# Cross-attention by FFT-style products plus a low-rank FFN: the weights' spectrum from sums and differences of lag pairs, plain fp32 products, and another order of stages

### Which function is being tuned?

```python
x = x + autocorrelation(layernorm(x), ctx, ctx)
    # corr = ifft(fft(q) * conj(fft(k))).real along the positions, per channel
    # w, idx = top_k(corr over the 128 lags, 9); w = softmax(w)
    # out[pos] = sum_i w_i * v[min(idx_i + pos, 127)]
xn = layernorm(x)
scores = 8 * softmax(xn @ Wr.T + br)             # 8 heads
x = x + 2 * einsum("bshr,hor,bsh->bso", xn @ A.T, B, scores)   # rank 16 per head
```

### What was edited?

The plain matrix products take the place of the split ones, and all splitting (matrices, context, WT, FFN's B, z) goes. For W's spectrum GpSimd now adds and subtracts the two halves of the lags (CR and CI deliver the second half in turned order), so that the cosine part needs 64 rows and the sine part the other 64. W and the spectrum products on VectorE are each done in wider instructions. The FFN copy goes first in ScalarE's slot, its exponentials go ahead of the copy of xT; TensorE's slot begins with `low` and `ffn_half`. The first loads, the first group's moments and the preparation of A and B are placed differently.

```diff
             def spectrum_of_W(g):
-                w_halves = [m[:, :] for m in WThl]
-                wait(pe, g_WTlo, g + 1)
-                wait(pe, v_PW, 4 * g)
...
-                split_product(pWr[:, :], MS["WR"], w_halves).then_inc(t_Wr, 1)
-                split_product(pWi[:, :], MS["WI"], w_halves).then_inc(t_Wi, 1)
+                wait(pe, a_WT, g + 1)
+                wait(pe, v_PW, 2 * g)
...
+                mm(pWr[:, :], M["SA"][0:64, :], WT[0:64, :], start=True, stop=True).then_inc(t_Wr, 1)
+                mm(pWi[:, :], M["SA"][64:128, :], WT[64:128, :], start=True, stop=True).then_inc(t_Wi, 1)
             def context(n, k, done):
-                split_product(pU[:, :], MS[k], [m[:, :] for m in Chl[n % 2]]).then_inc(done, 1)
+                mm(pU[:, :], M[k], CTX[n // 2 % CTXS][:, cols[n % 2]], start=True, stop=True).then_inc(done, 1)
             def ffn_half(f):
...
-                split_product(pO[:, :], [m[:, :] for m in zThl], [m[:, cols[f % 2]] for m in BThl]).then_inc(t_F, 1)
+                mm(pO[:, :], zT[:, :], BT[:, cols[f % 2]], start=True, stop=True).then_inc(t_F, 1)
```

```diff
 # TensorE, one slot; before: z, W^T, inverse, spectrum, spectrum of W, UR, x^T, UI, low (odd), ffn, correlation, low (even)
-                n, g, h, y, f = s + 1, s - 2, s - 3, s - 5, s - 6
+                n, g, h, l, e, f = s + 1, s - 2, s - 3, s - 4, s - 4, s - 6
+                if there(l):
+                    low(l)
+                if there(f):
+                    ffn_half(f)
                 if there(g):
                     transposed_W(g)
+                if there(s):
+                    spectrum(s)
                 if there(h):
                     inverse(h)
-                if there(s):
-                    spectrum(s)
                 if there(g):
                     spectrum_of_W(g)
...                                            # UR, x^T, UI as before
-                if h % 2 == 1 and there(h):
-                    low(h)
-                if there(f):
-                    ffn_half(f)
                 if there(s):
                     correlation(s)
-                if h % 2 == 0 and there(h):
-                    low(h)
+                if e % 2 == 1 and there(e):
+                    transposed_z(e)
```

```diff
 # ScalarE
+                if there(f) and f // 2 < BY_POOL:
...
+                    act.activation(ffn[:, cols[f % 2]], pO[:, :], ACT.Copy, scale=rs2l[f // 2 % 2][:, :]).then_inc(a_F, 1)
                 if there(g):
                     wait(act, t_WT, g + 1)
-                    act.copy(WThl[0][:, :], pU[:, :]).then_inc(a_WThi, 1)
                     act.copy(WT[:, :], pU[:, :]).then_inc(a_WT, 1)
...
-                if there(h):
-                    wait(act, t_XT, h + 1)
-                    act.copy(xT[h % 2][:, :], pO[:, :]).then_inc(a_XT, 1)
                 if there(c):
                     wait(act, v_shift, c + 1)
                     for k in range(NT):
                         last = act.activation(corr[k], corr[k], ACT.Exp, bias=shift[c % 2][:, k:k + 1])
-                        if k % 2:
-                            last.then_inc(a_E, 1)
+                    last.then_inc(a_E, 1)
+                if there(h):
+                    wait(act, t_XT, h + 1)
+                    act.copy(xT[h % 2][:, :], pO[:, :]).then_inc(a_XT, 1)
 # GpSimd, behind QK; the subtractions for WTlo, Clo and BTlo go
+                if there(c):
+                    for p, op in enumerate((ALU.add, ALU.subtract)):
+                        wait(pool, v_W, c + 1)
+                        wait(pool, t_WT, c - 1)
+                        pool.tensor_tensor(SA[c % 2][:, :, 64 * p:64 * p + 64], W[:, :, 0:64], W[:, :, 64:128],
+                                           op).then_inc(g_SA, 1)
 # VectorE; shift now stands ahead of both products with K (P), W ahead of the spectrum products
-                    for b in range(2):
-                        wait(dve, a_E, 2 * c + b + 1)
-                        dve.scalar_tensor_tensor(W[c % 2][:, 2 * b:2 * b + 2, :], left2[:, 2 * b:2 * b + 2, :], NEG,
-                                                 pC[b][:, 0:2, :], ALU.is_equal, ALU.mult).then_inc(v_W, 1)
+                    wait(dve, a_E, c + 1)
+                    dve.scalar_tensor_tensor(W[:, :, :].rearrange("p (b t) l -> p b t l", b=2),
+                                             left2[:, :, :].rearrange("p (b t) l -> p b t l", b=2), NEG,
+                                             pC01[:, :, 0:2, :], ALU.is_equal, ALU.mult).then_inc(v_W, 1)
...
+                if p == 0:
+                    dve.tensor_tensor(PW[:, 0:2, :], pW[:, :, :], U[r][:, :, :], ALU.mult).then_inc(v_PW, 1)
+                else:
+                    dve.tensor_tensor(PW[:, 2:4, :], pW[:, :, :], U[r][:, ::-1, :], ALU.mult).then_inc(v_PW, 1)
```

```diff
 # loads and preparation
-            sp.dma_start(X[:, 0:D], x[0]).then_inc(d_x[0], 16)
-            sp.dma_start(M_sb[:, 0:SW], mats[:, 0:SW]).then_inc(d_mat, 16)
             sp.dma_start(CTX[0][:, cols[0]], ctx[0][:, cols[0]]).then_inc(d_first, 16)
+            sp.dma_start(M_sb[:, 0:SW], mats[:, 0:SW]).then_inc(d_mat, 16)
+            sp.dma_start(X[:, 0:D], x[0]).then_inc(d_x[0], 16)
...
 # TensorE: A's transposes from slot 0 to 1, its mean to 2, B's transposes from slot 1 to 4
-                if s == 0:
-                    weights_A()
-                if s == 1:
-                    weights_B()
...
+                if s == 1:
+                    weights_A()
+                if s == 2:
+                    mean_of_A()
+                if s == 4:
+                    weights_B(0)
+                    weights_B(1)
 # VectorE: moments of the first x by bn_stats; the splitting of the matrices goes
-                dve.tensor_copy(Mhl[0][:, :], M_sb[:, to_split]).then_inc(v_Mhi, 1)
...
+                for p in range(2):
+                    dve.bn_stats(x_parts[:, p, :], X[:, cols[p]]).then_inc(v_parts, 1)
```

More of the change, by code:

```diff
@@ L27 @@
 WARM_UP = 2
+CTXS = 3
 DIRECT = 3
-SETS = ["UR", "UI", "WR", "WI", "FQ", "DR", "DI", "CR", "CI", "I"]
-SPLIT = SETS[:4]
+SETS = ["UR", "UI", "FQ", "CR", "CI", "SA", "DR", "DI", "I"]
+FIRST = 3
 def dft_matrices():
     n = np.arange(L)
-    even = np.outer(np.arange(1, 64), n) * (2 * np.pi / L)
-    odd = np.outer(2 * np.arange(64) + 1, n) * (np.pi / L)
+    m = n - (L - 1) / 2
+    even = np.outer(np.arange(1, 64), m) * (2 * np.pi / L)
+    odd = np.outer(2 * np.arange(64) + 1, m) * (np.pi / L)
     alt, one, zero = ((-1.0) ** n)[None], np.ones((1, L)), np.zeros((1, L))
@@ L52, in dft_matrices @@
     WI = np.concatenate([zero, -np.sin(even), sin_odd])
-    CR = np.concatenate([alt, 2 * np.cos(even)] * 2) / L
-    CI = np.concatenate([zero, 2 * np.sin(even)] * 2) / L
+    SA = np.concatenate([WR[:, 0:64].T, WI[:, 0:64].T])
+    lags = np.concatenate([n[:64], n[:63:-1]])
+    turn = np.outer(np.arange(1, 64), lags) * (2 * np.pi / L)
+    CR = np.concatenate([((-1.0) ** lags)[None], 2 * np.cos(turn)] * 2) / L
+    CI = np.concatenate([zero, 2 * np.sin(turn)] * 2) / L
     turns = np.concatenate([2 * np.arange(64), 2 * np.arange(64) + 1])[:, None] * (np.pi / L)
@@ L77, in build @@
         M = {k: M_sb[:, i * L:(i + 1) * L] for i, k in enumerate(SETS)}
-        Mhl = [sb(f"M{p}", [128, len(SPLIT) * L], FP32R) for p in ("hi", "lo")]
-        MS = {k: [m[:, i * L:(i + 1) * L] for m in Mhl] for i, k in enumerate(SPLIT)}
         X = sb("X", [128, NSEQ * D])
-        CTX = [sb(f"CTX{i}", [128, D]) for i in range(2)]
-        Chl = [[sb(f"C{p}{i}", [128, GW], FP32R) for p in ("hi", "lo")] for i in range(2)]
+        CTX = [sb(f"CTX{i}", [128, D]) for i in range(CTXS)]
         q = [sb(f"q{i}", [128, GW]) for i in range(2)]
-        UR = [sb(f"UR{i}", [128, GW]) for i in range(RING)]
-        UI = [sb(f"UI{i}", [128, GW]) for i in range(RING)]
+        U = [sb(f"U{i}", [128, 2, GW]) for i in range(RING)]
+        UR, UI = ([u[:, p, :] for u in U] for p in range(2))
         KQ = [sb(f"KQ{i}", [128, 3, HALF]) for i in range(2)]
@@ L90, in build @@
         left2 = sb("left2", [128, NT, L])
-        W = [sb(f"W{i}", [128, NT, L]) for i in range(2)]
+        W = sb("W", [128, NT, L])
+        SA = [sb(f"SA{i}", [128, NT, L]) for i in range(2)]
         top = sb("top", [128, NT, 16])
@@ L98, in build @@
         WT = sb("WT", [128, GW])
-        WThl = [sb(f"WT{p}", [128, GW], FP32R) for p in ("hi", "lo")]
         PW = sb("PW", [128, 4, GW])
@@ L105, in build @@
         ffn = sb("ffn", [128, D])
-        BT = ffn
-        BThl = [sb(f"BT{p}", [128, D], FP32R) for p in ("hi", "lo")]
+        BT = sb("BT", [128, D])
         pw = PW[:, :, :].rearrange("p (a b) c -> p a (b c)", a=2)
         A_sb, W_sb = pw[:, 0, :], pw[0:HEADS, 1, :]
-        B_sb = x2[0][:, :].rearrange("p (h c r) -> p h c r", h=HEADS, r=RANK)
-        B_by = x2[1][:, :].rearrange("p (c h r) -> p c h r", h=HEADS, r=RANK)
+        B_sb = sb("B_sb", [128, HEADS, DC, RANK])
+        B_by = sb("B_by", [128, DC, HEADS, RANK])
```

(153 more changed lines are left out.)

126 lines of the change are left out of this document (33 added, 93 removed).

### Where does the old version spend its time?

The page is one execution under the profiler, slowest core; times in us unless marked ns, Lnnn a source line. Parts: engine busy times, 40 slices in busy tenths (PEclk is TensorE's granted clock), DMA queues, the critical chain, the costliest instruction groups (busy, mean ns, idle before and its releaser), DMA issues.

```text
span 396.3 us, 6968 instructions
## 1 busy us (share of the span) xinstructions
PE 342.7 (86%) x1948; PEld 223.6 (56%) x1948; DVE 314.1 (79%) x1211; ACT 253.3 (64%) x594; POOL 275.6 (70%) x338
## 2 busy tenths in 40 slices
PE   3728668889999999999999999999999999997764
PEld 1416445546576666666666666565756666665442
DVE  1023787798989989899999999989899998999543
ACT  3244665766776768687777767777767676554420
POOL 1213286767888788888888888888887888767430
PEclk9557699999999999999999999999999999999996
DMA  6463242233335353534334242435353313130202
GB/s 228 101 204 93 63 125 53 66 86 93 93 89 141 94 147 94 146 95 127 115 80 153 59 139 84 137 86 146 91 142 90 94 42 94 42 93 1 81 26 106
DMA packets 23557, 40.00 MB, mean 101 GB/s; under 512 B 3128, under 2 KB 16440, under 8 KB 23520
## 3 DMA queue, kind: packets, MB, share of 16 engines
q1 hardware_dynamic: 23520, 39.57, 35.0%
HBM read 18.58 MB, written 8.39 MB: 68 GB/s over the span
## 4 chain that ended last, share of the span: by engine, by line
PE 40%; ACT 18%; DVE 17%; POOL 11%; issue 8%; DMA 4%; SPq 1%; DVEq 0%; POOLq 0%
PE pO L330 7%; PE pL L368 6%; PE pC L310 5%; POOL WTlo L604 5%; PE pQ L298 4%; DMA CTX<-in_ctx 4%; DVE W L769 4%; DVE PW L675 4%; ACT squares L466 3%; DVE P L682 3%; PE pU L178 3%; ACT UR L528 3%; POOL RI L589 3%; ACT ffn L549 2%; PE pU L180 2%
## 5 line engine op out<-in xcount | busy, mean ns | idle before, releaser
L589 POOL TENSOR_TENSOR RI<-PW 128x512 f32<-128x512 f32 x64 | 81.0, 1276 | 35.2 <-DVE PW L675 35.2
L330 PE MATMUL pO<-RI,M_sb 128*128 128x512 f32 x128 | 64.8, 608 | 5.0 <-POOL RI L589 2.3
L604 POOL TENSOR_TENSOR WTlo<-WT,WThi 128x512 fp32r<-128x512 f32 x32 | 40.8, 1275 | 28.0 <-ACT WT L505 28.0
L617 POOL TENSOR_TENSOR Clo<-CTX,Chi 128x512 fp32r<-128x512 f32 x32 | 41.3, 1289 | 21.9 <-ACT Chi L482 21.9
L178 PE MATMUL pU<-Chi,Mhi 128*128 128x512 f32 x64 | 30.1, 470 | 23.3 <-ACT UR L528 21.4
L682 DVE TENSOR_TENSOR P<-pQ,KQ 128x512 f32<-128x512 f32 x64 | 43.1, 681 | 2.4 <-DMA KQ<-UI 2.2
L769 DVE SCALAR_TENSOR_TENSOR W<-left,pC 128x256 f32<-128x256 f32 x64 | 26.8, 421 | 17.7 <-ACT pC L537 17.4
L368 PE MATMUL pL<-ABT,xT 128*128 128x136 f32 x256 | 36.6, 286 | 1.3 <-ACT xT L532 1.3
L310 PE MATMUL pC<-M_sb,QKR 64*128 64x128 f32 x256 | 29.9, 305 | 8.4 <-DVE W L769 8.4
L537 ACT ACTIVATE pC<-pC,shift 128x128 f32<-128x128 f32 x128 | 36.2, 360 | 0.0
L298 PE MATMUL pQ<-q,M_sb 128*64 128x256 f32 x256 | 35.9, 402 | 0.0
(11 more groups left out here) (119 smaller groups left out, 897.8 us busy)
## 6 DMA issues: line engine op xcount, KB each, us to landing
X<-in_x SPq DMA_DIRECT2D x16, 512.0 KB, 4.3
KQ<-UI SPq DMA_DIRECT2D x64, 128.0 KB, 2.4
CTX<-in_ctx SPq DMA_DIRECT2D x15, 512.0 KB, 3.6
out<-X SPq DMA_DIRECT2D x13, 512.0 KB, 5.0
KQ<-UR SPq DMA_DIRECT2D x64, 64.0 KB, 2.0
out<-X SPq DMA_DIRECT2D x6, 256.0 KB, 2.0
M_sb<-in_mats SPq DMA_DIRECT2D x2, 320.0 KB, 4.9
CTX<-in_ctx SPq DMA_DIRECT2D x2, 256.0 KB, 5.9
```

What stands on the lines that cost most here:

```text
L330: last = mm(pO[:, :], M[k], RI[p][:, :], start=(p == 0), stop=(p == 1))
L589: pool.tensor_tensor(RI[p][:, :], PW[:, 2 * p, :], PW[:, 2 * p + 1, :], (ALU.add, ALU.subtract)[p]).then_inc(g_RI, 1)
L604: pool.tensor_tensor(lo[:, :], WT[:, :], hi[:, :].bitcast(FP32), ALU.subtract).then_inc(g_WTlo, 1)
L617: pool.tensor_tensor(lo[:, :], CTX[m // 2 % 2][:, cols[m % 2]], hi[:, :].bitcast(FP32), ALU.subtract).then_inc(c_Clo, 1)
```

### How long did it take before?

| | before |
|---|---|
| median of the runs | 395.78 us |
| the profiled execution: own time / span | 398.14 us / 396.3 us |
| TensorE (PE) busy | 342.7 us, 86% |
| VectorE (DVE) busy | 314.1 us, 79% |
| GpSimd (POOL) busy | 275.6 us, 70% |
| ScalarE (ACT) busy | 253.3 us, 64% |
| 150 to 200 us: PE, DVE, POOL, ACT busy of 50 us | 47.62, 45.84, 41.26, 37.70 us |
| W select and multiply (L769), 128x256, two per group | 421 ns each, 17.4 us idle in all before them for ACT's exponentials (L537) |
| spectrum products on DVE (L675), 128x512, four per group, 150 to 250 us | 676 to 684 ns each |
| low part of WT (L604) and of the context (L617) on POOL, one per group | 1275 and 1289 ns each |
| high part of WT (L504) and of the context (L482) on ACT, one per group, 150 to 250 us | 579 and 640 ns each |
| QK sum on POOL (L637), 128x256 | 737 ns |
| one of the three products of a split product, as it stands in the chain of waits | 0.23 us |
| copy of UR on ACT (L528), in the chain of waits | 0.59 us |

### What did the forecast say?

The prediction took a loop through TensorE, ScalarE and VectorE to bound the slot: 10.8 us against 10.49 over some 29 slots, +9 us, less 8 us at the start, gives 397 us; 8 times in 10 between 380 and 412.

### Did it help?

The edit cost 5.6% of the run time.

| | before | after |
|---|---|---|
| median of the runs | 395.43 us | 417.79 us (417.18 to 418.31) |
| ratio, 95% interval | | 1.0558 (1.0512 to 1.0604): slower |
| span of the profiled execution | 396.3 us | 415.6 us |
| last correlation (TensorE) starts at | 360.23 us | 377.35 us |

What follows compares the result with a forecast made beforehand.

Steps and rivals of the forecast that it cites:

- the loop through TensorE, ScalarE and VectorE: Steady part: correlation after W is read from pC, TensorE down to UR, ScalarE's copy and exponentials, next W; sets the slot.
- correlation with low and z: First TensorE terms of the loop after the change: correlation 1.16 us and low 1.0 us; no term for z.
- hand-overs: Term of the loop for passing work from one engine to the next, put at 0.2 us.
- the start: Before the steady part: without splitting matrices and awaiting A and B in slots 0 and 1, 8 us less.
- the new loop: Steady slot after the change, low and FFN inside it every time: 10.8 us against 10.49, +9 us over some 29 slots.
- TensorE's work: Per slot: context and FFN lose 0.5 us, W's two overlapping products win 0.1 to 0.5 back, so it stays.
- the strongest slower way: W's two products run one after the other and gaps between stages stay: slot 11.1 us, kernel 409 us.

### Why was the prediction wrong?

**The main cause.** With FFN and low first in TensorE's slot, the way from one W to the next leads through everything that TensorE does down to UR, then through ScalarE's copy of UR, the exponentials and W itself. This circle takes 11.26 us per group of channels where before a group took 10.47, and over the 27 groups of the steady part that is 21.4 us, more than the whole difference of 19.3 us between the spans of the two profiled executions; the rest of the kernel gave 2 us back. Exchanging the exponentials and the copy of UR on ScalarE, which opens the circle and changes no work, brought the kernel from 417.8 to 394.9 us. Putting low and the FFN product first in the kernel before, with its split products, cost 42 us (439.2 against 397.3), some 12 of them for a stop ahead of the inverse that the change itself avoids.

**The loop was named rightly for the kernel after, and its length was 0.46 us short.** The prediction said that the loop through TensorE, ScalarE and VectorE sets the slot and that low and FFN now stand inside it in every slot; it gave 10.8 us. This is the step that failed: the durations of its terms. Measured against forecast: inverse 1.91 for 1.72, UR 1.07 for 0.86, correlation with low and z 2.31 for 2.16, hand-overs 0.28 for 0.2, exponentials 1.03 for 1.15, W's spectrum 1.06 for 1.1. Two of the misses have one root. I priced a plain product as two passes of 0.43 us taken from the middle of a stage. Next to a stage on 64 rows or 64 columns TensorE needs longer: UR's product, behind W's spectrum on 64 rows, starts 0.96 us before the next stage (206.23 and 207.19), and its term in the chain, up to the end of its last pass, is 1.07. Transposes, spectrum (64 columns) and inverse together take 3.46 us from start to start (212.94 to 216.40), where in the order of before they took 3.26 (216.15 to 219.41). The FFN's product, between two stages on all 128 rows and columns, took the 0.86 us it was priced at. The third miss is another: low alone takes 1.12 us in the chain of waits before, where 1.0 was put for it, and the transposed z, up to 0.26 us in every second slot, had no term. A product that ends a stage on which another engine waits has to be priced to the start of that engine, and not by its pace. 0.46 us times 27 slots is 12 us, of the 21 by which the 397 us were too low; the start makes 4, the end 2, and most of the rest is the profiled execution before, which was 2.7 us above its median.

**For the kernel before the same loop was taken to set the slot, and its trace has another chain.** In its steady part two slots together are one chain of 20.97 us, and the exponentials are not in it. It leaves the loop at the copy of UR and goes through ScalarE's later stages, the high and low part of WT and VectorE's products to W (four of its lines):

```profile
200.82 0.59 ACT UR L528
...
207.51 1.27 POOL WTlo L604
...
212.34 0.55 DVE PW L675
...
212.93 0.85 DVE W L769 x2
```

So the 10.49 us that the new loop was compared with were measured rightly, but they were not the length of an old loop that had been made longer. The splitting that the change removed stood in this chain (Chi 0.51, WThi 0.48, WTlo 1.27 us in two slots), and the change replaced that chain by a longer one.

**The start gave 4 us and not 8.** The prediction counted 8 us for the start. The first correlation came 6.4 us earlier, but A and B still had to be prepared, and now inside running slots. In the chain of waits after, A's sixteen transposes fill 37.77 to 42.62 us, between the correlations of groups 1 and 2, and A's mean follows in the next slot:

```profile
37.77 0.40 PE pL L266
...
42.42 0.20 PE pW L267
...
51.46 2.06 PE pO L275 x16
```

By the correlation of group 4 the lead was 4.2 us, 73.35 against 77.60; how much of the 2.2 us lost on the way is due to A and how much to the longer loop was not parted. The granted clock from 15 to 35 us was 0.74, where it was 0.51 before. The end of the kernel took 2.2 us more, for which the prediction had no term.

**TensorE's work was said to stay, and it grew a little.** Freed of the loop, TensorE is busy 97.54 of 100 us and a slot still takes 10.40 us. Before, it took 10.47 with TensorE busy 95.39 of the same 100 us. With low, FFN and xT's copy back in their old places and the new arithmetic kept, the kernel took 407.8 us, 12 more than before. In every second slot TensorE was full there and 0.47 us longer than before, but the chain of waits went through VectorE's two wide spectrum products behind W, and which of the two makes the 12 us stays open. What is left of the change is not free by itself; in the new order with the loop opened it costs nothing (394.9 against 397.3). The two parts do not add up: the order costs 42 us with the split products and 10 with the plain ones. Some 12 of the 42 are the stop ahead of the inverse: with plain products the inverse moved next to the FFN product again cost 12 us too (430.1 against 417.8). The rest is not parted by a run. In the chain of waits with the split products W's spectrum stands in the circle with 1.59 us, where the two products on 64 rows take 1.06, which is 14 us in 27 slots, and xT's copy stands in it with 0.49; against that only half of the exponentials does (0.51 for 1.03). The low part of WT and ScalarE's second copy are not in it.

**Of the two reasons of the strongest slower way one did not occur.** It had W's two products run one after the other and the gaps between stages stay, 11.1 us and 409 us (by its own terms, 0.61 us in 29 slots less 8 at the start, 405.5). The two products ran at the same time (1.06 us for both); the slot was longer still, by the dearer products beside the stages on 64 rows and columns and by low. The range ended at 412 us. With the terms as measured, 11.26 x 27 against 10.47 x 27, 21 us, less 4 at the start and plus 2 at the end, the same sum gives about 415 us.

The Trainium skill, Perfetto Trace Analysis, section "Identifying the Most-Contended Engine", advises to find the most contended engine, by occupancy and for TensorE by its FLOP utilization and the busy share of its weight loads, and to optimize it first. In this case the busy shares of all four engines fell (TensorE 86 to 84%, its weight loads 56 to 43%, VectorE 79 to 73%) while the time rose by 5.6%, so these shares did not show the cause; only with the loop opened was TensorE busy nearly all the time (97.54 of 100 us).

### What carries over to other kernels?

In a software pipeline with engines that work in a fixed order, look for circles: follow one buffer that is overwritten (here the bank pC) from its writer through all readers back to the writer, with every stage that stands in between in each engine's order, and add up the durations. If the circle is longer than the busiest engine's slot, moving a stage into it costs its full length in every slot, and moving one out is worth that much at most, whatever the engine shares say: at its new place the stage can wait for something else, as low did, put back alone, for xT's copy (424.9 us for 417.8). Price the stages up to the moment at which the next engine starts, and ask of every neighbour whether it uses the same PSUM bank.

### What did the runs show of the hardware?

Two plain fp32 products on 64 rows each, one on the lower and one on the upper half of the array, start together and take 1.06 us, where one on 128 rows takes 0.86 to 0.96 us. The timeline of the kernel after:

```profile
205.17 0.69 PE L346 MATMUL pW<-WT,M_sb 64*128 64x512 f32 x1
205.17 0.69 PE L347 MATMUL pW<-WT,M_sb 64*128 64x512 f32 x1
205.70 0.59 PE L346 MATMUL pW<-WT,M_sb 64*128 64x512 f32 x1
...
206.23 1.13 PE L351 MATMUL pU<-CTX,M_sb 128*128 128x512 f32 x2
207.19 0.60 PE L358 MATMUL pO<-M_sb,x 128*128 128x128 f32 x4
```

The Trainium skill, TensorEngine Tiling (Array Packing), section "Key Properties", says that tiles operate independently and can multiply in parallel; this trace agrees. It also says that a change of the tiling mode drains the engine. The passes here, 0.53 us apart in the products on 64 rows (205.17, 205.70, 206.23) and 0.43 us on average in the FFN's product between two stages on 128 rows and columns, are compatible with that, but no run here separates the drain from other causes. A product that starts after a stop of 0.24 us takes 0.96 us too (203.74 to 204.70 in the run with nearly the old order), with no stage on 64 rows beside it.

A split product of three fp32r passes advances TensorE by 3 x 0.23 = 0.69 us, a plain fp32 one by 0.86 us, both at a granted clock of 1.00 (2.4 GHz). And a VectorE product of 128x1024 from PSUM took 1.216 us where two of 128x512 had taken 0.680 each: 0.14 us won by the wider form, which the kernel after spends waiting for the exponentials.
